# Difference products of a wave pair: one accumulation group on 128 partitions in place of two 64x64 tiles

**Profiler page.** How to read it: one execution, slowest core, us unless ns; L and a number is a source line. 1 busy time by engine, 2 the same in 40 slices (tenths; PEclk the granted TensorE clock), 3 DMA queues, 4 the chain that set the end, 5 groups by cost and what they waited for, 6 DMA issues and landing times.

```text
span 174.5 us, 2951 instructions; the slowest of 8 cores (171.5 to 174.5 us)
## 1 busy us (share of the span) xinstructions
PE 137.3 (79%) x1051; PEld 105.5 (60%) x1056; DVE 105.8 (61%) x420; ACT 46.5 (27%) x110; POOL 46.7 (27%) x109
## 2 busy tenths in 40 slices
PE   6745986887988779979999999998333338899992
PEld 2533874786976556756666788885111124489992
DVE  1588796332347447888898886623544445387553
ACT  4112552345352374212113222225000000132220
POOL 7798879999021210000000000004300000200000
PEclk9975599999999999975555555555555555699999
DMA  5579970000000000141000000000000000000001
GB/s 130 81 205 214 359 290 8 2 0 0 4 0 0 0 2 13 32 121 45 0 0 4 0 0 6 0 0 0 4 0 0 0 0 0 0 2 4 0 0 30
DMA packets 2556, 6.78 MB, mean 39 GB/s; under 512 B 512, under 2 KB 1774, under 8 KB 2286
## 3 DMA queue, kind: packets, MB, share of 16 engines
q1 hardware_dynamic: 2346, 6.28, 12.9%
q10 hardware_dynamic: 196, 0.33, 1.0%
HBM read 5.39 MB, written 1.21 MB: 38 GB/s over the span
## 4 chain that ended last, share of the span: by engine, by line
PE 56%; DVE 24%; DMA 7%; issue 5%; ACT 4%; SPq 1%; POOL 1%; POOLq 0%; DVEq 0%; ACTq 0%
PE PS L1047 52%; DVE hit L944 6%; DMA SM<-in_small_dram 4%; DVE WS L913 3%; DVE MM L908 2%; DMA PT<-cost_skewed 2%; ACT QT L494 1%; DMA cost_skewed<-PT 1%; DVE top L790 1%; PE PS L1151 1%; PE PS L1084 1%; DVE K L729 1%; DVE K L728 1%; DVE bst L690 1%; DVE XN L697 1%
## 5 line engine op out<-in xcount | busy, mean ns | idle before, releaser
L1047 PE MATMUL PS<-idle 128*128 128x512 bf16 (+1 forms) x49 | 18.8, 481 | 3.9 <-POOL idle L348 1.5
L1047 PE MATMUL PS<-WS,ident 64*64 64x128 f32 (+1 forms) x112 | 18.8, 401 | 1.5 <-DVE WS L913 0.8
L1047 PE MATMUL PS<-hs,blk 128*128 128x1 f16 x39 | 7.3, 186 | 14.1 <-DVE hit L944 14.1
L944 DVE SCALAR_TENSOR_TENSOR hit<-JH,PS,FT 128x16 f32<-128x16 f32 x39 | 9.9, 255 | 11.9 <-PE PS L1047 11.9
L913 DVE TENSOR_TENSOR_SCAN WS<-MM,WS,PT 64x64 f32<-64x64 f32 x44 | 15.1, 343 | 1.5
L480 POOL TENSOR_SCALAR XO<-X,AW 128x128 f32<-128x128 f32 x2 | 1.2, 610 | 54.7 <-DVE FX L894 54.7
L1047 PEld LDWEIGHTS PS<-hs,blk 128*128 128x128 f16 x39 | 4.1, 104 | 17.3 <-DVE hit L944 17.3
L649 ACT ACTIVATE US<-PS,tiny 128x128 f16<-128x128 f32 (+1 forms) x14 | 5.1, 363 | 29.8 <-PE PS L1047 29.8
L908 DVE TENSOR_TENSOR MM<-WS 64x64 f32<-64x64 f32 x54 | 11.5, 212 | 2.6 <-PE PS L1047 0.9
L1047 PEld LDWEIGHTS PS<-WS,ident 64*64 64x64 f32 x112 | 11.3, 204 | 2.5 <-DVE WS L913 2.3
L463 POOL TENSOR_SCALAR std<-mv 128x2 f32<-128x2 f32 x5 | 1.2, 232 | 42.4 <-DVE mv L693 42.4
(11 more groups left out here) (266 smaller groups left out, 330.4 us busy)
## 6 DMA issues: line engine op xcount, KB each, us to landing
MW<-in_moe_dram SPq DMA_DIRECT2D x1, 2048.0 KB, 12.5
MW<-in_moe_dram SPq DMA_DIRECT2D x1, 1028.0 KB, 13.8
cost_skewed<-W13L SPq DMA_DIRECT2D x2, 448.0 KB, 5.2
wi<-in_ffn_dram SPq DMA_DIRECT2D x1, 576.0 KB, 8.7
PT<-cost_skewed SPq DMA_DIRECT2D x1, 416.0 KB, 4.6
AW<-in_attn_dram ACTq DMA_DIRECT2D x1, 258.0 KB, 4.6
X<-in_x_dram SPq DMA_DIRECT2D x2, 128.0 KB, 3.5
CX<-in_ctx_dram SPq DMA_DIRECT2D x1, 243.5 KB, 4.3
```

Source lines behind the costliest of these rows:

```text
L944: V.scalar_tensor_tensor(hit[:, :, :], JH[:, :, :], came, bc(FT[:, i // RW:i // RW + NB, i % RW, i // RW].unsqueeze(2), [P, NB, 2]), ALU.i ...
L1047: return nc.tensor.matmul(o, l, r, start=start, stop=stop, **kw)
```

**Starting point.**

| what | value |
|---|---|
| time, median of 3 runs | 177.49 us (177.2 to 177.55) |
| span of the profiled execution, slowest core | 174.5 us (cores 171.5 to 174.5) |
| busy: PE / DVE / ACT / POOL | 137.3 / 105.8 / 46.5 / 46.7 us |
| chain that ended last | PE 56%, DVE 24%, DMA 7%, issue 5% |
| granted clock, 66 to 75.3 us | 1.00 |
| granted clock, 75.3 to 76.6 us | 0.83 |
| granted clock, 76.6 to 150 us | 0.50 |
| granted clock, 152 to 160 us | 1.00 |
| first difference product of successive pairs | 76.62, 79.91, 83.19 us; later 104.92, 109.51 us |
| DVE busy, 80 to 90 and 100 to 110 us | 8.98 and 7.57 us |

**Reference program.**

```python
def _dtw_cost(D):
    row0 = jnp.cumsum(D[0])
    def row_step(prev_row, d_row):
        first = d_row[0] + prev_row[0]
        def col_step(left, inp):
            d_ij, up, diag = inp
            r = d_ij + jnp.minimum(jnp.minimum(up, left), diag)
            return (r, r)
        _, rest = lax.scan(col_step, first, (d_row[1:], prev_row[1:], prev_row[:-1]))
        ...
# the backtrack picks, at each cell, the first smallest of
cd, cu, cl = R[i-1, j-1], R[i-1, j], R[i, j-1]      # then moves there
...
contrib = small[i_idx] * valid[:, None].astype(small.dtype)
expanded = jnp.zeros((T_large, d), dtype=small.dtype).at[j_idx].add(contrib)
```

**Modification.** POSF and NEGF are 64 partitions by 192 columns, zero but for the identity (or its negative) in the middle 64. The slice of 128 columns that begins at 64 for row 0 and at 0 for row 1 puts the product on output partitions 0 to 63 or 64 to 127 and zeros on the others. The number of products stays at eight a pair. The comparison that builds PA gets a second operation, an addition of 2.0 to JO.

```diff
-        ... NEGF = ..., sb("NEGF", [HB, HB])
+        ... NEGF = ..., sb("NEGF", [HB, 3 * HB])
+        POSF = sb("POSF", [HB, 3 * HB])
...
-            step.link(G.tensor_scalar(NEGF[:, :], ident[0:HB, 0:HB], -1.0, None, ALU.mult))
+            step.link(G.memset(NEGF[:, :], 0.0))
+            step.link(G.memset(POSF[:, :], 0.0))
+            step.link(G.tensor_scalar(NEGF[:, HB:2 * HB], ident[0:HB, 0:HB], -1.0, None, ALU.mult))
+            step.link(G.tensor_copy(POSF[:, HB:2 * HB], ident[0:HB, 0:HB]))
...
-            step.link(V.tensor_scalar(PA[:, :], JO[:, :], lohi[:, 0:1], None, ALU.is_ge))
+            step.link(V.tensor_scalar(PA[:, :], JO[:, :], 2.0, lohi[:, 0:1], ALU.add, ALU.is_ge))
...
-                    o = [PS[r * HB:(r + 1) * HB, DF[b], c:c + nw] for r in range(RW)]
+                    o = PS[:, DF[b], c:c + nw]
                     for r in range(RW):
-                        mm(o[r], ident[0:HB, 0:HB], plus(r), stop=False, skip_group_check=True)
-                    for r in range(RW):
-                        ins = mm(o[r], NEGF[:, :], minus(r), start=False, skip_group_check=True)
+                        at_r = slice(HB - r * HB, 3 * HB - r * HB)
+                        mm(o, POSF[:, at_r], plus(r), start=r == 0, stop=False, skip_group_check=True)
+                        ins = mm(o, NEGF[:, at_r], minus(r), start=False, stop=r == RW - 1, skip_group_check=True)
```

More of the change, by code:

```diff
@@ L197, in build @@
         jtmp = WS[0:2, 0, 0:W]
-        NEG, FARI, NEGF = sb("NEG", [P, P], F16), sb("FARI", [P, P], F16), sb("NEGF", [HB, HB])
+        NEG, FARI, NEGF = sb("NEG", [P, P], F16), sb("FARI", [P, P], F16), sb("NEGF", [HB, 3 * HB])
+        POSF = sb("POSF", [HB, 3 * HB])
         SEL = sb("SEL", [P, 5 * NI], F16)
```

**After the run.** Run time went up by 13.1%.

The changed kernel takes 200.38 us (median of 4 runs, 199.96 to 201.12) against 177.42 us before (median of 4 runs, 177.20 to 177.55): the ratio is 1.131, 95% interval 1.126 to 1.136. The profiled execution spans 198.7 us where 174.5 us stood before; the table divides the spans of core 0, which differ by 24.2 us where the measured times differ by 23.0. Medians in this document are of all runs, while ratios and their intervals leave out slow runs (one die behind the other, or a time over 1.5% above the fastest), so that a ratio can differ from that of the two medians.

A forecast was written before the change was run, and what follows sets the result against it. VectorE was taken to pace the waves up to about 96 us, TensorE alone from there. With the full clock, 5.9 us saved in the last waves and about 0.6 in the tail gave 177.5 - 6.5 = 171.0 us, range 169.0 to 196.5.

The forecast's parts named there:

- Before, the two 64-wide tiles overlap.: Difference products in the waves: wide ones cost a pair 1.7 us at full clock, 3.4 at half, against 0.88 and 1.7.
- I think it likelier than not that the full clock holds.: TensorE in the waves: longer products fill its pauses, so the full clock stays and differences cost 1.7 us; faster 0.50.
- What the full clock would be worth.: Last nine waves at VectorE's pace: 4.5 pairs times 4.6 - 3.3 us saves 5.9 us, the tail about 0.6 us.
- the favourable case: Full clock holds through the waves: 171.0 us, 6.5 us below 177.5; faster was given 0.50.
- The way to the other side.: Clock stays 0.50 in the waves: pairs take 4.7 us instead of 3.28, giving 195.5 us; slower was given 0.47.
- The rival case: Clock stays 0.50: +9.5 us for 6.5 pairs, +7.7 for the last 4.5, 0.8 for the single wave; slower 0.47.
- Set-up and mask.: Extra set-up on GpSimd and the second operation in the path mask's comparison: cost nothing that ends last.

**Why the prediction was wrong.**

**The cause of the measured time.** The wide stationaries took away an overlap. Before, the float32 products of the two rows had stationaries of 64 columns and wrote different halves of the output partitions, and TensorE worked on both at once: their records start about 0.01 us apart, and the next two products follow 0.43 us later at the granted clock of 0.50. A product with a stationary of 128 columns covers both halves, has no other beside it, and takes the same 0.43 us. The eight products of a pair of waves therefore take 3.71 us in place of 1.90, on an engine that had 0.1 to 0.2 us a pair to spare in the early waves (9.42 and 9.65 busy us in ten) and none in the late ones. With the stationaries made 64 wide again, each row on its own half, and the rest of the change kept, the kernel took 176.17 us, 0.998 of the kernel before. With wide stationaries in the order of the kernel before it took 199.92 us, so the order is not what costs.

That narrow products overlap, and are not merely half as long, follows from how often their records come. In its late waves the kernel before also has small products with nothing beside them, a narrow stationary and one moving column. Four of their records take 0.45 us, 0.11 us each:

```profile
102.59 0.58 PE L1047 MATMUL PS<-ident,WS 64*64 64x1 f32 x4
103.04 0.56 PE L1047 MATMUL PS<-ident,RV 64*64 64x1 f32 x4
```

In the last single wave, with 64 moving columns and narrow stationaries, four records take 0.22 us (116.94 to 117.18 us in the run with the narrow stationaries), 0.055 us each. That is twice as often as the lone ones come, so two are in work at once.

A wide product has a floor of its own: with 64 moving columns instead of 128 it stayed 0.43 us behind the one ahead, and the kernel at 198.85 us. Two narrow ones went from 0.43 to 0.22 us with the same halving. One reading fits all of these spacings, and no run was made to test it: at 0.50 a float32 record takes 0.107 us for 64 columns and 0.213 us for 128, by the larger of its stationary and moving columns, and narrow records on different halves run two at a time. That the floor of a wide product is the load of its stationary is likely, but no run parted it from other costs of the width. Nor did a run keep the wide stationaries without the common accumulation group. But outside the waves the kernel before has two float32 products of 128 by 128 whose four records take 0.98 us at 0.50 (145.78 to 146.76 us), so the price of the width does not need that group.

The Trainium skill, "TensorE: Matmul & The Clock Gate", section "LDWEIGHTS (loading the stationary operand)", says that a load goes by its columns and not by its rows, with columns divided by 1.2 as its nanoseconds. The traces agree that columns count and rows do not: a wide record comes every 0.213 us at 0.50 over 64 rows, and every 0.11 us at 1.00, the same in cycles, over 128 rows. In size they agree for the float16 products of the waves, whose loads of 128 columns last 0.10 to 0.11 us where the rule gives 107 ns. For float32 they differ: the wide records of the waves come no closer than 0.213 us at 0.50, with 64 moving columns too, and the rule allows half of that; what the trace shows holds.

**"Before, the two 64-wide tiles overlap."** This step, that the wide products lose an overlap and cost twice the time, was right. Its size was a little low: 3.4 us for the eight at 0.50, where 3.71 were measured, since each burst begins with a first product of 0.59 us. The Trainium skill, "TensorEngine Tiling (Array Packing)", section "Tiling Modes", says that different tiles can work in parallel; this trace agrees, with the starts of two rows' records about 0.01 us apart.

**"I think it likelier than not that the full clock holds."** This is the step that failed and turned the sign. The argument was that longer products fill the pauses at 71.5 to 76.6 us and keep the engine at work. Ahead of the fall they filled part of them: TensorE was busy for 2.91 of the 3.30 us from 71.5 us on, against 3.64 of 4.66 us in the kernel before. Later they filled all, with 30.00 of 30 us busy from 110 to 140 us. Yet on the profiled core the clock fell at about 74.8 us, where before it fell at about 76.2, and it stayed at 0.50. On the other cores it fell up to 0.7 us earlier or up to 3 us later than before, and stayed down on all. Four shapes were tried in the waves. Stationaries of 64 rows by 64 columns, 64 by 128 and 128 by 64 were granted 0.50, and 128 by 128 kept 1.00, 2.4 GHz, on all cores, with ones or with zeros in the added rows. The pauses were the wrong thing to look at: the run that kept the full clock had more of them (9.0 to 9.3 busy us in ten from 80 to 100 us). Why this shape kept it is open, and whether it would bring the clock back up from 0.50 no run shows. The Trainium skill, "TensorE: Matmul & The Clock Gate", section "What's actually happening", says that the clock follows how busy the engine has been; by the busy time of the records this trace does not agree, as an engine without idle time stayed at 1.2 GHz.

**What the full clock would be worth.** The prediction had 171.0 us, 6.5 us less. In the run with 128-by-128 stationaries and zeros in the added rows, which was granted it, the kernel took 176.50 us, 0.996 of before with an interval that holds 1 (0.989 to 1.003). So the favourable case was mis-sized too. The prediction let the last waves go at VectorE's 3.3 us a pair; they went at 3.75 us, since wide differences of 2.0 us and the small products, eight records in 0.55 us twice a pair, still filled TensorE (9.86 busy us in ten). From the first scan of wave 5 to the last scan that run is 2.5 us shorter than before on core 0 (35.9 against 38.4), and the tail gained nothing.

**The way to the other side.** The rival case named the mechanism that happened, 0.50 with TensorE setting the pace, and put it at 195.5 us. (Its first term, 4.7 less 3.28 us for 6.5 pairs, is 9.2 us and not 9.5.) The measured time is 3.9 us above the upper end of the range. The terms of the rival case were too small. A pair in the early waves grew by 1.6 us, from 3.28 to 4.89, not by 1.4. A late pair grew by 1.9 us, from 4.59 (104.92 to 109.51 us) to 6.48 (121.20 to 127.68 us), not by 1.7. The last single wave was given 0.8 us more and took 2.4: its eight products have 64 moving columns, which the narrow ones turned into 1.2 us (116.59 to 117.83 us before) while the wide ones stayed at 3.6 us (138.57 to 142.18 us). This single wave and the last pair come after VectorE's last scan, and together they make 4.2 of the 4.5 us that were added behind the waves.

**Set-up and mask.** They were said to cost nothing, and no cost shows: the run with narrow stationaries contains both, at 0.998 of before (0.995 to 1.002).

**What to carry to other kernels.**

Before joining two small products into one by padding a stationary with zeros, look whether they already run side by side: records that start together are the sign, and here the padding doubled the time of the same eight products. Read the timeline of an experiment too before calling a theory refuted. The run that was to break the overlap by its order left it in place, and its time alone would have spoken against the overlap. An engine with a slack of 0.1 to 0.2 us in 3.3 must not be given more cycles in the hope of a faster clock, unless a run with those shapes has shown the clock that is granted.

**What the runs showed of the hardware.**

- Two float32 products with stationaries of 64 columns on different halves of the output partitions ran at once: starts about 0.01 us apart, the next two 0.43 us later at 0.50 and 0.22 us later at 1.00. They did so too when the program put another product between them.
- A float32 product with a stationary of 128 columns came 0.43 us after the one ahead at 0.50 and 0.22 us at 1.00, and with 64 instead of 128 moving columns no sooner. Two narrow ones needed 0.43 us with 128 moving columns and 0.22 us with 64.
- TensorE without an idle microsecond in 30 stayed at 1.2 GHz with stationaries of 64 rows by 128 columns. With 128 by 128 it was at 2.4 GHz through all waves, with visible pauses (9.0 to 9.3 busy us in ten) and with zeros in half of the rows.
- Narrow stationaries over 128 rows in place of 64 were 0.8% slower (interval 0.3% to 1.3%) at the same spacing of products; the reason is open.
